# Transformer block and ternary feed-forward on eight cores: the first stage, its unread products and four identity products rearranged

## What was changed

- ScalarE loads the table of the exponential early, by an activation on a constant.
- `w0` is laid out by pair and comes in two loads, the second behind `wv`.
- The keys' normalised input is turned into two banks and scaled in two halves (`zk_half`, `zk_made`); the first keys are made in halves, `zv` in halves; the first low keys too.
- The wait for the bound on the values and its product go behind both score products; the low first queries go behind the maxima. The second queries have other columns of their bank.
- The copy of `fixed` goes from ScalarE to GpSimd. The second queries are read before the weights are split.
- Unread products: two of 128 columns become two of 512; two are added behind the turn of the first maxima, one before the residual, five in the two norms, two behind the turn of `z2`.
- The residual base is made earlier and in two parts; two of the checks for low bits of the weights move behind the steps on VectorE, one on ScalarE behind the table load.
- The identity products of residual and bias `b2` move from behind the first layer to the wait before it.

```diff
-START_PRODUCTS, FIRST_PRODUCTS = 12, 2
-NORM_PRODUCTS, TWO_NORMS_PRODUCTS, LAST_LAYER_PRODUCTS = 6, (6, 6), 2
+START_PRODUCTS, FIRST_PRODUCTS, TURN_PRODUCTS = 12, 2, 2
+H_PRODUCTS, NORM_PRODUCTS, TWO_NORMS_PRODUCTS, SPLIT_PRODUCTS = 1, 6, (8, 9), 2
...
+K_HALF = (slice(0, 2 * P), slice(2 * P, 4 * P))
+Q_PART = {j: slice(0, OWN_TOKENS) for j in range(PAIRS)}
+Q_PART[1] = slice(OWN_TOKENS, 2 * OWN_TOKENS)
...
-                sp.dma_start(w0[:], a["w0"]).then_inc(s["w0_in"], 16)
+                sp.dma_start(w0[:, 0], a["w0"][:, 0]).then_inc(s["w0_in"], 16)
                 sp.dma_start(wv[:], a["wv"]).then_inc(s["wv_in"], 16)
+                sp.dma_start(w0[:, 1], a["w0"][:, 1]).then_inc(s["w0b_in"], 16)
...
+                def first_keys():
+                    pe.wait_ge(s["zk_half"], 1)
+                    pe.matmul(ps[:, KB, K_HALF[0]], w0[:, 0, 1, :], zk[:, K_HALF[0]], start=True, stop=True)
                     pe.wait_ge(s["zk_made"], 1)
+                    pe.matmul(ps[:, KB, K_HALF[1]], w0[:, 0, 1, :], zk[:, K_HALF[1]], start=True, stop=True).then_inc(s["k_out"], 1)
...
                 whole_queries(0)
-                whole_keys(0)
-                warm_up(FIRST_PRODUCTS, P)
+                first_keys()
+                warm_up(FIRST_PRODUCTS, WARM)
                 score_maxima(0, 0)
+                score_maxima(0, 1)
+                pe.wait_ge(s["zv_made"], 1)
                 pe.wait_ge(s["bound_parts"], 1)
                 pe.matmul(ps[:, BOUND, 0:1], ones[:], w_top[:], start=True, stop=True).then_inc(s["bound_out"], 1)
-                score_maxima(0, 1)
                 whole_queries(1)
-                whole_keys(1)
+                second_keys()
                 pe.wait_ge(s["v_scales_set"], 1)
                 value_tile(0)
                 turn_maxima(0)
+                warm_up(TURN_PRODUCTS, 0)
...
-                keep_warm(NORM_PRODUCTS, WARM)
+                pe.wait_ge(s["rows_in"], 16)
+                for t in range(QT):
+                    pe.matmul(ps[:, A_BANK[t], 0:D], ident[:], row("b2"), start=True, stop=False)
+                keep_warm(H_PRODUCTS, FILL_BANK)
+                for t in range(QT):
+                    pe.wait_ge(s["h_made"], t + 1)
+                    pe.matmul(ps[:, A_BANK[t], 0:D], ident[:], hid[:, t, :], start=False, stop=False)
+                keep_warm(NORM_PRODUCTS, FILL_BANK)
                 turn(y, YT_BANK, s["y_made"], s["y_turned"])
...
-                for t in range(QT):
-                    pe.matmul(ps[:, A_BANK[t], 0:D], ident[:], hid[:, t, :], start=True, stop=False)
-                    pe.matmul(ps[:, A_BANK[t], 0:D], ident[:], row("b2"), start=False, stop=False)
...
                     turn(z2, Z_BANK, s["z2_made"], s["z2_turned"])
+                    keep_warm(SPLIT_PRODUCTS, FILL_BANK)
...
+                act.wait_ge(s["half_set"], 1)
+                act.activation(warm[:], half[:], ACT.Exp)
                 act.wait_ge(s["vec_in"], 16)
...
+                value_inputs(0)
                 queries_in(0)
-                act.wait_ge(s["fixed_in_s"], 32)
-                act.activation(fixed[:], fixed_in[:], ACT.Copy).then_inc(s["fixed_made"], 1)
+                value_inputs(1).then_inc(s["zv_made"], 1)
                 keys_in(0)
                 act.wait_ge(s["zk_made"], 1)
-                act.activation(zv[:], ps[:, ZT_K, :], ACT.Identity, bias=col("lnv_b"), scale=col("lnv_s")).then_inc(s["zv_made"], 1)
                 act.activation(zkh[:], zk[:], ACT.Copy).then_inc(s["zkh_made"], 1)
                 act.wait_ge(s["zq_made"], 1)
                 act.activation(zqh[:], zq[:], ACT.Copy).then_inc(s["zqh_made"], 1)
+                queries_in(1)
                 weights_hi(0)
-                queries_in(1)
...
-                queries_lo(0)
...
                 bound_parts()
                 maxima(0, 0)
                 value_scales()
                 maxima(0, 1)
-                keys_lo(0)
+                dve.wait_ge(s["q1_made"], 2)
+                queries_lo(0)
                 shift_rows(0)
+                first_keys_lo()
                 queries_lo(1)
```

More of the change, by code:

```diff
@@ L57 @@
 FFN_PARTS = ((0, 3), (3, 6), (6, 8), (8, FFN_GROUPS))
-LOW_IN_STEP = {3: (0,), 4: (1,), 5: (2,), 6: (3, 4)}
+LOW_IN_STEP = {3: (0,), 4: (1,), 5: (2,)}
+LOW_BEHIND_STEPS = (3, 4)
 LOW_BY_ACT = (5, 6, 7, 8, 9)
@@ L83 @@
 BOUND = 2
-WARM = 2
+WARM = 0
 K_BANK = {1: PV}
+K_HALF = (slice(0, 2 * P), slice(2 * P, 4 * P))
+Q_PART = {j: slice(0, OWN_TOKENS) for j in range(PAIRS)}
+Q_PART[1] = slice(OWN_TOKENS, 2 * OWN_TOKENS)
 LAST_PV = (2, 0)
@@ L96 @@
 FILL_BANK = 0
-ZT_K, ZT_Q = PV, SC + 1
+ZT_K, ZT_Q = (PV, 2), SC + 1
 V_TILES = [(t, part) for part in range(2) for t in range(KT)]
@@ L126, in build @@
         negp = tensor("negp", [P, P])
-        w0 = tensor("w0", [P, 2, WHOLE * P])
+        w0 = tensor("w0", [P, WHOLE, 2, P])
         wv = tensor("wv", [P, AHD])
@@ L182, in build @@
         trv, tr = ({k: tensor(f"{n}_{k}", [P, QT]) for k in NORMS} for n in ("trv", "tr"))
-        names = ("w0_in vec_in rows_in fixed_in_s picks_in negp_in wv_in wo_in mlp_in "
-                 "half_set calm_set fixed_cleared ident_filled ident_made negp_cleared v_asked v_rooted z_made z_turned zk_made zq_made zkh_made zqh_made zkl_made zql_made zv_made "
+        names = ("w0_in w0b_in vec_in rows_in fixed_in_s picks_in negp_in wv_in wo_in mlp_in "
+                 "half_set calm_set fixed_cleared ident_filled ident_made negp_cleared v_asked v_rooted z_made z_turned zk_half zk_made zq_made zkh_made zqh_made zkl_made zql_made zv_made "
                  "wkh_made wqh_made wkl_made wql_made fixed_made ones_set bound_parts bound_out v_scales_set "
-                 "v_out v_hi v_lo k_out q_out k1_made q1_made k2_made q2_made "
+                 "v_out v_hi v_lo k_out q_out k1_made q1_made k2_half k2_made q2_made "
                  "sc_out max_made max_turned shift_made st_out exp_made phi_made plo_made plo_last last_cast pv_out recip_made norm_made att_turned att_made att6_made att7_act att7_dve "
@@ L271, in split_product, with second_keys @@
                     return ins
-                def whole_keys(j):
+                def first_keys():
+                    pe.wait_ge(s["zk_half"], 1)
+                    pe.matmul(ps[:, KB, K_HALF[0]], w0[:, 0, 1, :], zk[:, K_HALF[0]], start=True, stop=True)
                     pe.wait_ge(s["zk_made"], 1)
-                    if j:
-                        pe.wait_ge(s["zv_made"], 1)
-                    pe.matmul(ps[:, K_BANK.get(j, KB), :], w0[:, 1, tile(j)], zk[:], start=True, stop=True).then_inc(s["k_out"], 1)
+                    pe.matmul(ps[:, KB, K_HALF[1]], w0[:, 0, 1, :], zk[:, K_HALF[1]], start=True, stop=True).then_inc(s["k_out"], 1)
+                def second_keys():
+                    pe.matmul(ps[:, K_BANK[1], :], w0[:, 1, 1, :], zk[:], start=True, stop=True).then_inc(s["k_out"], 1)
                 def whole_queries(j):
-                    pe.wait_ge(s["w0_in"], 16)
+                    pe.wait_ge(s[("w0_in", "w0b_in")[j]], 16)
                     pe.wait_ge(s["zq_made"], 1)
                     if j:
-                        pe.wait_ge(s["q2_made"], j)
-                    pe.matmul(ps[:, QB, 0:OWN_TOKENS], w0[:, 0, tile(j)], zq[:], start=True, stop=True).then_inc(s["q_out"], 1)
+                        pe.wait_ge(s["q1_made"], j)
+                    pe.matmul(ps[:, QB, Q_PART[j]], w0[:, j, 0, :], zq[:], start=True, stop=True).then_inc(s["q_out"], 1)
                 def keys(j):
@@ L342, in shifted @@
                     u = j % SLOTS
+                    if (j, c) == (0, 0):
+                        pe.wait_ge(s["k2_half"], 1)
+                    elif c == 0 or j == 0:
+                        pe.wait_ge(s["k2_made"], j + 1)
                     if c == 0:
-                        pe.wait_ge(s["k2_made"], j + 1)
                         pe.wait_ge(s["q2_made"], j + 1)
@@ L446, in keep_warm, with warm_up @@
                         pe.matmul(ps[:, bank, :], phi[0][:, 0, 0, 0:P], phi[0][:, 0, 1, :], start=True, stop=True)
-                def warm_up(count, columns=512):
+                def warm_up(count, bank):
                     for _ in range(count):
-                        pe.matmul(ps[:, WARM, 0:columns], calm[:, 0:P], calm[:, 0:columns], start=True, stop=True)
+                        pe.matmul(ps[:, bank, :], calm[:, 0:P], calm[:], start=True, stop=True)
                 pe.wait_ge(s["calm_set"], 1)
-                warm_up(START_PRODUCTS)
+                warm_up(START_PRODUCTS, WARM)
                 pe.wait_ge(s["ident_made"], 1)
                 pe.wait_ge(s["z_made"], 1)
-                for bank in (ZT_Q, ZT_K):
+                for part, bank in ((0, ZT_Q), (0, ZT_K[0]), (1, ZT_K[1])):
+                    if part:
+                        pe.wait_ge(s["z_made"], 2)
                     for t in range(2):
[L458 to L464, removed]
```

(54 more changed lines are left out.)

## The computation

```python
def attn_block(x):                      # own scales and biases for q, k, v
    q = heads(ln(x, lnq) @ Wq + bq); k = heads(ln(x, lnk) @ Wk + bk); v = heads(ln(x, lnv) @ Wv + bv)
    scores = q @ k.T / sqrt(128)
    scores[first query, last key] += -999
    h = softmax(scores) @ v @ Wo + bo + x
    return gelu_tanh(ln(h, lnm) @ W1 + b1) @ W2 + b2 + h

def ffn(x):                             # w1, w2, h1, h2, w3 hold only -1, 0, 1, with a scale for each output
    h = silu(x @ w1.T * s1) * (x @ w2.T * s2)
    h = gelu(h @ h1.T * t1); h = gelu(h @ h2.T * t2)
    return h @ w3.T * s3

x = x + norm(attn_block(norm(x)))
x = x + norm(ffn(norm(x)))
```

## The kernel as it stood

| | |
|---|---|
| median of 3 timed runs | 113.13 us (109.82 to 114.18) |
| profiled execution's own time | 108.62 us |
| its span, slowest core | 106.9 us (the cores: 104.9 to 106.9) |
| mean granted TensorE clock of that core | 0.981 of full |
| busy, share of the span | TensorE 84%, VectorE 68%, ScalarE 63%, GpSimd 46% |

### Its profile

How to read it: one execution, slowest core, us unless ns; L and a number is a source line. 1 busy time by engine, 2 the same in 40 slices (tenths; PEclk the granted TensorE clock), 3 DMA queues, 4 the chain that set the end, 5 groups by cost and what they waited for, 6 DMA issues and landing times.

```text
span 106.9 us, 2514 instructions; the slowest of 8 cores (104.9 to 106.9 us)
## 1 busy us (share of the span) xinstructions
PE 90.0 (84%) x954; PEld 68.1 (64%) x954; DVE 72.3 (68%) x171; ACT 67.7 (63%) x119; POOL 49.3 (46%) x59
## 2 busy tenths in 40 slices
PE   4994497998899999899898995999986986899940
PEld 1342252573868679678586884889944824798930
DVE  2462992976866759959959899658464384869252
ACT  0026945469889987787697688599584703934600
POOL 5070193035493998846829969980020040430020
PEclk9999967999999999999999999999999999999998
DMA  2995799799960000000000000000000000000001
GB/s 71 219 235 177 212 395 303 210 237 388 418 270 3 6 3 0 6 0 0 0 6 0 0 3 6 0 6 0 0 0 6 0 0 0 3 0 0 9 6 49
DMA packets 3638, 8.69 MB, mean 81 GB/s; under 512 B 670, under 2 KB 2088, under 8 KB 3624
## 3 DMA queue, kind: packets, MB, share of 16 engines
q1 hardware_dynamic: 3024, 8.26, 24.7%
q10 hardware_dynamic: 600, 0.24, 0.9%
HBM read 5.74 MB, written 0.13 MB: 55 GB/s over the span
## 4 chain that ended last, share of the span: by engine, by line
PE 44%; DVE 32%; issue 13%; ACT 6%; POOL 2%; POOLq 1%; DVEq 0%; ACTq 0%
DVE negp L923 8%; PE ps L359 6%; PE ps L308 5%; PE ps L450 5%; DVE k L910 4%; DVE val L955 4%; PE ps L270 3%; PE ps L326 3%; PE ps L432 3%; DVE q L915 3%; DVE att L942 2%; DVE attT L948 2%; PE ps L277 2%; PE ps L284 2%; PE ps L364 2%
## 5 line engine op out<-in xcount | busy, mean ns | idle before, releaser
L825 POOL TENSOR_TENSOR plo<-p,phi 128x512 f16<-128x512 f32 x28 | 32.0, 1165 | 17.8 <-ACT phi L649 17.8
L642 ACT ACTIVATE p<-ps 128x512 f32<-128x512 f32 x32 | 17.5, 595 | 8.4 <-PE ps L359 3.7
L923 DVE TENSOR_REDUCE negp<-ps 128x2 f32<-128x1024 f32 x16 | 19.5, 1221 | 1.7 <-PE ps L326 1.4
L649 ACT ACTIVATE phi<-p 128x1024 f16<-128x1024 f32 x14 | 14.8, 1060 | 0.6
L359 PE MATMUL ps<-q,k 64*128 64x256 f32 x192 | 15.1, 279 | 0.0
L359 PEld LDWEIGHTS ps<-q,k 64*128 64x128 f32 x192 | 14.3, 185 | 0.7 <-issue 0.2
L385 PE MATMUL ps<-val,phi 128*128 128x65 f16 x112 | 11.7, 193 | 0.0
L387 PE MATMUL ps<-val,phi 128*128 128x64 f16 x112 | 11.7, 194 | 0.0
L388 PE MATMUL ps<-val,plo 128*128 128x65 f16 x112 | 11.6, 192 | 0.0
L385 PEld LDWEIGHTS ps<-val,phi 128*128 128x128 f16 x112 | 10.2, 96 | 0.9
L387 PEld LDWEIGHTS ps<-val,phi 128*128 128x128 f16 x112 | 10.3, 97 | 0.1
(11 more groups left out here) (176 smaller groups left out, 207.0 us busy)
## 6 DMA issues: line engine op xcount, KB each, us to landing
wf<-in_wf SPq DMA_DIRECT2D x2, 768.0 KB, 5.6
wfr<-wf SPq DMA_DIRECT2D x2, 768.0 KB, 12.4
wf<-in_wf SPq DMA_DIRECT2D x2, 512.0 KB, 9.1
wfr<-wf SPq DMA_DIRECT2D x2, 512.0 KB, 11.0
w<-in_w SPq DMA_DIRECT2D x2, 256.0 KB, 7.8
wv<-in_wv SPq DMA_DIRECT2D x1, 512.0 KB, 6.4
wo<-in_wo SPq DMA_DIRECT2D x1, 512.0 KB, 10.9
wqk<-in_wk SPq DMA_DIRECT2D x2, 192.0 KB, 6.6
```

The lines of the kernel that those rows point to most:

```text
L642: act.activation(p32[:, c, h, :], ps[:, st_bank("s", n), :], ACT.Exp, scale=1.0 / ROOT)\
L649: act.activation(phi[j % 2][:, c, :, :], p32[:, c, :, :], ACT.Copy).then_inc(s["phi_made"], 1)
L825: pool.tensor_tensor(plo[j % 2][:, c, h, :], p32[:, c, h, :], phi[j % 2][:, c, h, :], ALU.subtract)\
L923: dve.tensor_reduce(negp[:].rearrange("p (h w) -> p h w", h=2)[:, :, t], ps[:, bank:bank + 2, :], AX, ALU.max, negate=True).then_inc(s["ma ...
```

## Forecast, written ahead of the run

TensorE's busy middle only slides left; gains come before the first shift row and behind attention: 2.2 + 0.9 = 3.1 us, giving 105.5 (profiled), 110.0 (timed median) or 106.7 (lowest timed). Forecast 107.0 us, range 103.8 to 110.6.

## On the chip

Change in run time: -4.0%.

The changed kernel takes 105.21 us (median of 10 runs, 104.02 to 106.55) against 109.90 us of the kernel before (10 runs, 108.52 to 114.18). The ratio is 0.960 with an interval of 0.953 to 0.967, which is 4.4 us of 109.9. All ratios here leave out the executions in which the cores of one half of the chip ran over 1% longer at a lower clock, or which took over 1.5% more than the fastest of the same kernel, so a ratio is not quite the quotient of two medians. In the profiled execution seven cores end between 101.4 and 102.7 us; core 2, which the page shows, ends at 104.2 us, as its clock fell in the first stage, where the others' did not.

The account below looks back on a forecast made before the run.

Parts of the forecast that it names:

- the first stage: The 18 us before the first shift row: 2.6 us earlier, counted as 2.2 us.
- The bound's wait: Between the two score products: TensorE no longer waits there for VectorE's bound on the values; no size given.
- The table load: Ahead of the queries' input: loaded early, its 1.28 us leaves the path and first keys begin about 1.3 us sooner.
- The clock: Between 13 and 18.5 us, granted at 0.69 of full: most of that stretch at full clock, worth about 1.3 us.
- The loss before the second pair: VectorE's queue of low parts before the second pair's maxima: the early gain of 2.6 us counts as 2.2.
- The identity products: Behind attention, before the second layer: residual and bias products move into an idle gap, saving 0.9 of 1.0 us.
- The unread products of the two norms: Behind attention: five more cost 1.15 us and just fit the 1.16 us left idle before the turn.
- The way to slower: Clock falls over the first shifted scores, added unread products overrun gaps by 1 to 3 us: 115.5 us; slower, chance 0.04.

## Afterwards

### Why the prediction held, and where it was off

The prediction was 107.0 us (103.8 to 110.6) and faster by over 2%; the kernel took 105.21 us against 109.90, a ratio of 0.960 (0.953 to 0.967). Direction and range held; the gain summed to 3.1 us where 4.4 us were measured. The base of the sum moved as well: it had three timed runs with a median of 113.13 us, and ten runs gave 109.90 us.

**Main cause: the first stage.** From the first turn of the input to the first shift row the kernel before needs 9.53 us on cores whose TensorE clock stays at 2.4 GHz and 11.1 to 11.5 us on those where it falls to 1.2 GHz, five of eight in the profiled execution. After the change it is 7.35 to 7.58 us on six of eight. So 2.2 us are shorter waits and up to 1.9 us the clock. The prediction had 1.3 us for each, took 0.4 us off and counted 2.2 in all; what it lacked is 0.9 us of waiting for the bound and 0.6 us of the clock. The two waits of TensorE, for the table load and for the bound, on a core of the kernel before that keeps its clock; in the changed kernel the first is gone on all eight cores and the second on six:

```profile
9.06 0.67 PE L284 MATMUL ps<-zq,w 128*128 128x256 f32 x2 [1.36 <-ACT zq L634]
...
12.72 0.38 PE L470 MATMUL ps<-w_top,ones 128*128 128x1 f32 x2 [0.84 <-DVE w_top L899]
```

- *The bound's wait, which the prediction named but gave no price.* Between the two score products TensorE waited 0.84 us for a bound that VectorE makes by a reduction of 1.22 us, behind the low first queries. With only this order changed in the kernel before, the stage is 8.63 us on cores that keep their clock, 0.9 below 9.53: this is the missing term of the sum. In the changed kernel, where the keys come earlier, the old order put back alone costs more: TensorE waits 1.46 us, the stage grows by 1.5 us on the one core that keeps its clock and to 10.3 to 10.6 us on the seven that lose it, and the kernel takes 107.35 us, ratio 0.990.
- *The table load, 1.3 us expected.* Put back on the path alone, it adds 1.3 us to the stage, and the kernel takes 106.32 us, ratio 0.977. Size and mechanism were right, and 0.9 and 1.3 us make up the 2.2 us of shorter waits.
- *The clock, 1.3 us expected "with fewer gaps and more unread products".* The mechanism was right and the size is 1.9 us. The prediction took the second keys and the first value tile, 1.71 and 1.34 us of the chain at the lower level; at full clock they hold it for 0.86 us each (core 5 of the changed kernel), which gives its 1.3 us. The second queries ahead of them fall too, 1.00 us against 0.54, and were not counted. The two halves of the quoted phrase are not alike either. The unread products alone, in the kernel before, changed nothing (ratio 0.9995, 0.997 to 1.002). Shorter waits alone, in the changed kernel without its new unread products there, keep the clock in the stage on all eight profiled cores, and on four it then falls just behind it, for 1.5 us between the first shift row and the residual sum; the kernel takes 105.82 us against 105.21.
- *Which wait brings the fall.* In the four profiled kernels with the bound between the score products the clock fell behind that wait on 18 of 32 cores; in the four with the bound behind both products it fell there on 1 of 32, a core on which the weights `wv`, which the bound reads, landed late and the wait was back (a second such core kept its clock). A fall ahead of it, to 0.72 between 7 and 13 us, came on 5 of the 40 cores with the table load late and on none of the 24 with it early.
- *The loss before the second pair, 0.4 us expected.* The time from the first shift row to the residual sum grew from 60.05 to 60.27 us: 0.2 us.
- *The identity products, 0.9 us expected.* From the residual sum to the second layer's statistics 6.79 us became 5.89 us, and moving these products alone (with one unread product between them) in the kernel before gave the same 5.89 us. Right.
- *The unread products of the two norms "just fit".* They do: the norms take 3.53 us before and after. The prediction saw in them only a risk. Without them, in three profiled executions of kernels that keep the old twelve, the feed-forward (from the last normalisation ahead of it to the last statistics) took 14.1 us on 16 cores and 15.3 to 15.5 us on 8; with the change's nineteen, in five, it took 14.1 us on all 40. The plainest pair: with the identity products moved alone four cores of eight took 15.3 us; with the same move and the seven more unread products none did. Moving the identity products alone gained 0.9 us in the block, and the kernel took 108.96 us, ratio 0.995 (0.989 to 1.001). Is the loss in the feed-forward theirs? Four cores had it once with nothing changed near, in the longest of eleven executions. In the profiled executions every core with a mean granted clock below 0.97 fell twice (0.963 to 0.965 with a fall in both the first stage and the feed-forward). In the executions behind the ratios, cores below 0.97 are 4 of 40 with the identity products moved alone, 4 of 216 in the kernel before and in that with only the first stage's unread products changed, and none of 48 in the changed kernel. So the move seems to make the loss more frequent; why it does, as the gap of 1.16 us ahead of the feed-forward's products is as long without it, is not shown.

The way to slower, the clock falling behind the turn of the maxima, was seen, but only without the two unread products there: on four cores of the changed kernel with the old ones, and on one of the kernel before with only the order of the bound changed. The keys' halves and the two loads of `w0` were not tried by themselves. What stays open is core 2 of the changed kernel: there `wv` lands at 9.48 us, the bound is late, TensorE waits 1.12 us for it, and the stage takes 10.03 us. Core 5 waited 1.14 us in the same place, kept its clock and took 8.45 us. The new order of loads need not be the reason: `wv` landed between 7.4 and 9.8 us on the 32 cores profiled with the old order and between 6.9 and 9.9 us on the 32 with the new one. But a landing at 9.76 us cost nothing where the table load was still late (a stage of 8.69 us), and in the shorter stage one at 9.48 us holds the bound back.

### What to carry to other kernels

Where TensorE's clock drops, first remove the wait ahead of the drop, as both the wait and the slow work behind it come back: here 1.5 us and about 1.7 us for one wait that stood ahead of work that did not need it. Price every wait that a change removes: the one left without a price held 0.9 us. Unread products were worth adding here only in the gaps that remained, and taking work off TensorE ahead of such a gap (four identity products, 0.9 us gained, and 1.2 us lost behind the gap on four cores of the profiled execution) is best done together with filling it. Read such a change by stage and on all cores, since the slowest core's clock hides what the other seven show.

### What the runs showed of the hardware

The granted clock differs between cores that run the same program in the same execution: five of eight fell in the first stage before (0.69 to 0.70 of full between 13 and 18.5 us), three kept 1.00. In the changed kernel without its new unread products in the first stage, a gap of 0.98 us cost nothing on four cores and 1.5 us on the other four, and core 2 and core 5 of the changed kernel had gaps of 1.12 and 1.14 us, of which only the first lost the clock. So a gap is a chance of a fall and not a fall, and the time of eight cores, set by the slowest, takes the worst of eight draws. A table load of ScalarE cost about its own 1.28 us on the path (1.3 us of the stage), and the activation behind it began 0.02 us after it.
